# Layer norms turned batch by batch inside the attention rounds, and the last MLP begun among the last attention items

### What does this kernel compute?

```python
def _forward(x, xf_1, xf_2, ...):
    res = x
    h = _layer_norm(x, ln1_scale, ln1_offset)
    x = res + _cross_attention(h, xf_1, wq1, bq1, wk1, bk1, wv1, bv1, wo1, bo1, bias_k1, bias_v1)
    res = x
    h = _layer_norm(x, ln2_scale, ln2_offset)
    x = res + _cross_attention(h, xf_2, wq2, bq2, wk2, bk2, wv2, bv2, wo2, bo2, bias_k2, bias_v2)
    h = _layer_norm(x, ln_mlp_scale, ln_mlp_offset)
    h = jax.nn.gelu(h @ w_fc1 + b_fc1, approximate=False) @ w_fc2 + b_fc2
    return x + h
```

### Which lines change?

- The norm of half of the tokens is cut into two batches of two tiles. Batch `b` is normalised in the item before, and turned by four transposes through bank OTHER alone, in items 3 and 4 or 11 and 12.
- The key/query tile of the norm's item no longer waits for the scaled norm; the other tile does.
- First-layer tiles 0 and 1 of the last MLP run in items 14 and 15 of the last round, tile 2 ahead of the last context, tile 3 between the two last output tiles, which both use bank OTHER.
- The last norm's second half is normalised after MLP tile 7 and turned by TensorE between two parts of the second layer.

```diff
-        LATE_NORM, EARLY_NORM = 11, 3
+        TURN_AT = {"first": {3: 2, 4: 3}, "leave": {11: 0, 12: 1}, "enter": {3: 2, 4: 3}, "last": {11: 0, 12: 1}}
+        MLP_AHEAD = {14: 0, 15: 1}
...
-            return ps_proj[:, (KQ_BANK, OTHER_BANK)[k % 2], :]
+            return ps_proj[:, KQ_BANK if k % 2 == 0 or k == 3 else OTHER_BANK, :]
... GpSimd, in the round
+                    if n + 2 in TURN_AT.get(which, {}):
+                        b = TURN_AT[which][n + 2]
+                        first_deviations(norm, b, b if norm == 2 else b + 1)
... ScalarE, in the round
                     if n + 1 < ITEMS or which != "last":
                         exps(it, n + 1)
-                    if half is not None:
-                        norm_scaled(norm, half, 1)
+                    if b_turned is not None:
+                        batch_scaled(norm, b_turned)
...
+                    if b_turned is not None:
+                        batch_hi(norm, b_turned)
                     if n or which != "first":
                         context_hi1(it, which, n - 1)
+                    if which == "last" and n in MLP_AHEAD:
+                        mlp_gelu(MLP_AHEAD[n])
... VectorE, in the round
                     if n or which != "first":
                         context_lo1(it, which, n - 1)
-                    if late and n == LATE_NORM - 1:
-                        normalised(norm, 0)
-                    if early and n == (1 if which == "first" else EARLY_NORM - 1):
-                        normalised(norm, 1)
+                    if n in TURN_AT.get(which, {}):
+                        batch_norm_lo(norm, TURN_AT[which][n])
+                    if n + 1 in TURN_AT.get(which, {}):
+                        batch_normalised(norm, TURN_AT[which][n + 1])
+                    if which == "last" and n in MLP_AHEAD:
+                        mlp_parts(MLP_AHEAD[n])
... VectorE, after the rounds
             rounds(dve, long_round)
+            mlp_parts(2)
             context_lo1(8, "end", -1)
... TensorE
+                def batch_turned(n):
+
+                    L, b = LN[norm], turns[n]
+                    dst = other_bank().rearrange("p (c t) -> p c t", c=DC)
+                    if n - 1 in turns and not has_other(which, n - 1):
+                        pe.wait_ge(L.h32, turned_h32(norm, turns[n - 1]))
+                    else:
+                        other_free(n)
+                    pe.wait_ge(L.norm, 2 * (b + 1))
+                    for c in range(DC):
+                        for t in range(QC):
+                            last = pe.transpose(dst[:, c, t * P:(t + 1) * P], xn[:, 2 * b + t, c * P:(c + 1) * P],
+                                                ident[:, :])
+                    last.then_inc(L.turned, 1)
...
                 for n in range(ITEMS):
                     if n + 2 < ITEMS or which != "last":
                         scores(it, n + 2)
-                    if late and n == LATE_NORM:
-                        norm_tiles(0, n)
-                    if early and n == EARLY_NORM:
-                        norm_tiles(1, n)
+                    if n in turns:
+                        batch_turned(n)
                     transposes(it, n)
                     if has_kq(which, n):
                         kq_tile(n)
+                    if which == "last" and n in MLP_AHEAD:
+                        mlp_first(MLP_AHEAD[n])
... after the rounds
+            mlp_first(2)
             context(8, -1)
-            for n, bank in ((0, kq_bank()), (1, other_bank())):
-                pe.wait_ge(A1.acc, out_count(7, 13))
-                output_tile(8, bank, OTHER_AT[n][1], ITEMS)
+            for n in range(2):
+                if n == 0:
+                    pe.wait_ge(FFN[1].gelu, 2)
+                else:
+                    pe.wait_ge(A1.acc, out_count(8, 0))
+                output_tile(8, other_bank(), OTHER_AT[n][1], ITEMS)
+                if n == 0:
+                    mlp_first(3)
```

More of the change, by code:

```diff
@@ L163, in ps_norm, with turned_h32 @@
                 return ps_score[:, 0, c, :]
-            if s == 4 and half:
-                return (ps_trans, ps_ctx)[c][:, :]
-            return ps_proj[:, (KQ_BANK, OTHER_BANK)[c], :]
+            return (ps_trans, ps_ctx)[c][:, :]
+        def turned_h32(s, b):
+            return 2 * b if s == 2 else 2 * (b + 1)
         def fc2_bank(t):
@@ L333, in xattn_kernel @@
         LAST_UNIT_AT = 2
-        NORM_MLP_AT = {3: 0, 5: 1}
         NB_FC1 = F // P // 2
@@ L617, in long_round, with first_deviations @@
                         output_bias(norm, range(t, t + 2))
-            def first_deviations(s, b):
+            def first_deviations(s, b, count=None):
                 L = LN[s]
-                t0 = 2 * b
+                t0, k = 2 * b, count or b + 1
                 pool.wait_ge(L.stats, 4 * (b + 1))
@@ L625, in first_deviations @@
                                         ALU.add, ALU.mult).then_inc(L.pool, 1)
-                pool.wait_ge(L.pool, b + 1)
+                pool.wait_ge(L.pool, k)
                 nc.gpsimd.tensor_tensor(rstd[:, t0:t0 + 2], vare[:, t0:t0 + 2], half_pow[:, t0:t0 + 2],
@@ L688, in _ @@
             split_lo(7, ROUND_L1A + 1, 6)
-            deviations(4, 1)
+            for b in (2, 3):
+                first_deviations(4, b)
             split_lo(8, ROUND_L1A, 7)
@@ L714, in norm_hi, with batch_scaled, batch_hi @@
                 L = LN[s]
-                act.wait_ge(L.h32, DC * half + c + 1)
+                act.wait_ge(L.h32, (2 * DC if half else 0) + c + 1)
                 nc.scalar.activation(ht_hi[:, c, half * HALF:(half + 1) * HALF], xn_piece(half, c),
                                      ACT.Copy).then_inc(L.hi, 1)
+            def batch_scaled(s, b):
+                L, src = LN[s], other_bank().rearrange("p (c t) -> p c t", c=DC)
+                name = ("ln0a", "ln0b", "ln1a", "ln1b", "ln1c")[s]
+                act.wait_ge(L.turned, b + 1)
+                for c in range(DC):
+                    nc.scalar.activation(xn_batch(b)[:, c, :], src[:, c, :], ACT.Identity,
+                                         scale=col(name + "_w", c), bias=col(name + "_b", c)).then_inc(L.h32, 1)
+            def batch_hi(s, b):
+                L = LN[s]
+                act.wait_ge(L.h32, turned_h32(s, b))
+                nc.scalar.activation(ht_hi[:, :, b * S:(b + 1) * S], xn_batch(b), ACT.Copy).then_inc(L.hi, 1)
             def exps(it, n):
@@ L895, in _, with mlp_gelu, ffn @@
             exps(0, 0)
[L897 to L909, removed]
+            def mlp_gelu(k):
+                N = FFN[1]
+                act.wait_ge(N.fc1, k + 1)
+                if k >= 2:
+                    act.wait_ge(N.lo, k - 1)
+                else:
+                    act.wait_ge(A1.v_lo_odd if k % 2 else A1.v_lo, 8 * (NT // 2) + SEED)
+                nc.scalar.activation(tmp[:, k % 2, :], mlp_bank(k), ACT.Gelu,
+                                     bias=col("fc1", k % (F // P))).then_inc(N.gelu, 1)
+            def ffn():
+                for k in range(4, 2 * (F // P)):
+                    if k == F // P:
+                        for c in range(DC):
+                            norm_scaled(4, 1, c)
+                            norm_hi(4, 1, c)
+                    mlp_gelu(k)
             def context_hi1(it, which, m):
@@ L934, in long_round @@
                 for n in range(ITEMS):
-                    half = 0 if late and n == LATE_NORM else 1 if which in ("first", "enter") and n == EARLY_NORM else None
-                    if half is not None:
-                        norm_scaled(norm, half, 0)
+                    b_turned = TURN_AT.get(which, {}).get(n)
                     if n + 1 < ITEMS or which != "last":
                         exps(it, n + 1)
-                    if half is not None:
-                        norm_scaled(norm, half, 1)
+                    if b_turned is not None:
+                        batch_scaled(norm, b_turned)
                     act.wait_ge(A1.turned, it * ITEMS + (n + 1 + SEED))
@@ L955, in long_round @@
                         values_hi(v_count(it, n - 1), OTHER_AT[n - 1][1])
-                    if half is not None:
-                        for c in range(DC):
-                            norm_hi(norm, half, c)
                     if which == "leave" and n == 1:
@@ L975, in _ @@
             rounds(act, long_round)
+            mlp_gelu(2)
             context_hi1(8, "end", -1)
+            mlp_gelu(3)
             act.wait_ge(A1.proj, OUT_PROJ[1])
             split_hi(8, ROUND_L1A, 7)
-            ffn(1, ACT.Gelu, "fc1")
+            ffn()
         @block.vector
@@ L1002, in normalised @@
                 L = LN[s]
[L1003 to L1007, removed]
+                dve.wait_ge(LN[s - 1].lo, 2 * (half + 1))
                 dve.wait_ge(L.stats, 8 * (half + 1))
@@ L1012, in normalised, with batch_normalised, batch_norm_lo @@
```

(70 more changed lines are left out.)

### What did one profiled run look like?

The page is one execution under the profiler, slowest core; times in us unless marked ns, Lnnn a source line. Parts: engine busy times, 40 slices in busy tenths (PEclk is TensorE's granted clock), DMA queues, the critical chain, the costliest instruction groups (busy, mean ns, idle before and its releaser), DMA issues.

```text
span 867.3 us, 18203 instructions
## 1 busy us (share of the span) xinstructions
PE 814.3 (94%) x6128; PEld 727.4 (84%) x6128; DVE 598.8 (69%) x1169; ACT 532.3 (61%) x1227; POOL 374.4 (43%) x597
## 2 busy tenths in 40 slices
PE   5789988988999999999999899999999999997898
PEld 5667777767899999999999797999999999997688
DVE  5777776365777667776777777776776777767754
ACT  3566464644776676667666666666676676766431
POOL 3462231644453435436354645534354353444600
PEclk9999999999999999999999999999999999999999
DMA  5530001100010001001020100110010010101000
GB/s 171 200 94 2 2 2 38 50 2 0 14 50 20 31 14 50 24 12 48 24 99 13 50 25 13 50 37 26 25 50 25 12 36 24 38 14 37 1 25 25
DMA packets 18073, 31.89 MB, mean 37 GB/s; under 512 B 2513, under 2 KB 6098, under 8 KB 17746
## 3 DMA queue, kind: packets, MB, share of 16 engines
q1 hardware_dynamic: 17138, 26.77, 10.2%
q10 hardware_dynamic: 864, 4.19, 1.4%
HBM read 29.91 MB, written 1.05 MB: 36 GB/s over the span
## 4 chain that ended last, share of the span: by engine, by line
PE 76%; DVE 10%; ACT 4%; issue 4%; SPq 2%; POOL 2%; DMA 1%; DVEq 0%; ACTq 0%; POOLq 0%
PE ps_proj L1446 15%; PE ps_proj L1447 15%; PE ps_proj L1448 15%; PE ps_trans L1471 6%; PE ps_score L1446 4%; PE ps_score L1448 4%; PE ps_score L1447 4%; PE ps_ctx L1446 3%; PE ps_ctx L1447 3%; PE ps_ctx L1448 3%; DVE shift L1133 2%; DVE xn L1011 1%; DVE stats L995 1%; PE ps_score L1571 1%; DMA w_raw<-in_weights 1%
## 5 line engine op out<-in xcount | busy, mean ns | idle before, releaser
L552 POOL TENSOR_SCALAR probs<-probs,rden 128x257 f32<-128x257 f32 x256 | 120.8, 486 | 312.3 <-DVE rden L1032 311.4
L943 ACT ACTIVATE pt_hi<-ps_trans 128x512 fp32r<-128x512 f32 x128 | 76.8, 600 | 74.5 <-PE ps_trans L1471 73.9
L725 ACT ACTIVATE probs<-ps_score,nmax 128x257 f32<-128x257 f32 x256 | 118.4, 472 | 0.9 <-issue 0.8
L1389 DVE TENSOR_TENSOR pt_lo<-ps_trans,pt_hi 128x512 fp32r<-128x512 f32 x128 | 88.2, 689 | 26.0 <-ACT pt_hi L943 25.0
L523 POOL TENSOR_TENSOR w_lo<-w_raw,w_hi 128x512 fp32r<-128x512 f32 x72 | 96.7, 1350 | 16.3 <-ACT w_hi L701 16.3
L1446 PE MATMUL ps_proj<-ht_hi,w_lo 128*128 128x512 f32 (+1 forms) x192 | 79.7, 415 | 9.6 <-DVE ht_lo L1020 4.8
L1026 DVE TENSOR_REDUCE nmax<-ps_score 128x2 f32<-128x514 f32 x128 | 86.6, 677 | 0.0
L1219 DVE SCALAR_TENSOR_TENSOR kt_lo<-ps_proj,cols,kt_hi 128x512 fp32r<-128x512 f32 x64 | 48.0, 751 | 55.5 <-ACT kt_hi L821 55.3
L1219 DVE SCALAR_TENSOR_TENSOR qt_lo<-ps_proj,cols,qt_hi 128x512 fp32r<-128x512 f32 x64 | 48.0, 750 | 52.3 <-ACT qt_hi L821 52.3
L821 ACT ACTIVATE qt_hi<-ps_proj,cols 128x512 fp32r<-128x512 f32 x64 | 44.2, 691 | 56.4 <-PE ps_proj L1448 53.0
L821 ACT ACTIVATE kt_hi<-ps_proj,cols 128x512 fp32r<-128x512 f32 x64 | 44.1, 690 | 55.5 <-PE ps_proj L1448 54.5
(11 more groups left out here) (194 smaller groups left out, 2556.1 us busy)
## 6 DMA issues: line engine op xcount, KB each, us to landing
w_raw<-in_weights SPq DMA_DIRECT2D x86, 256.0 KB, 2.8
x_sb<-in_x SPq DMA_DIRECT2D x4, 256.0 KB, 3.2
ct_raw<-in_ctxt SPq DMA_DIRECT2D x4, 256.0 KB, 3.6
vrow<-in_vrows ACTq DMA_DIRECT2D x1, 1024.0 KB, 5.1
vtmp<-in_vrows ACTq DMA_DIRECT2D x1, 1024.0 KB, 7.8
vrow<-in_vrows ACTq DMA_DIRECT2D x1, 768.0 KB, 3.9
xn<-in_vrows ACTq DMA_DIRECT2D x1, 768.0 KB, 5.8
rows<-in_rows SPq DMA_DIRECT2D x1, 640.0 KB, 6.0
```

What stands on the lines that cost most here:

```text
L552: last = nc.gpsimd.tensor_scalar(e, e, rden[:, slot, c:c + 1], 1.0, ALU.mult, ALU.mult)
L725: last = nc.scalar.activation(probs[:, slot, c, 0:KEYS1], score_banks(n, KEYS1)[:, c, :], ACT.Exp, bias=nmax[:, slot, c:c + 1], accum_out= ...
L943: nc.scalar.activation(pt_hi[:, n % 2, :], ps_trans[:, :], ACT.Copy).then_inc(A1.pt_hi, 1)
L1389: nc.vector.tensor_tensor(pt_lo[:, n % 2, :], ps_trans[:, :], pt_hi[:, n % 2, :].bitcast(f32), ALU.subtract).then_inc(A1.pt_lo, 1)
```

### How fast was the old version?

| | |
|---|---|
| time, median of 3 runs | 871.47 us (870.33 to 874.87) |
| the profiled execution's own time | 869.07 us |
| its span | 867.3 us |
| TensorE busy | 814.3 us (94%) |
| VectorE, ScalarE, GpSimd busy | 598.8, 532.3, 374.4 us |
| TensorE busy, 320 to 420 us and 540 to 740 us | 100% |
| TensorE busy, 780 to 825 us | 35.7 of 45 us |
| share of TensorE in the chain that ended last | 76% |

### Did it help?

The edit hardly moved the run time (-0.31%).

| | before | changed |
|---|---|---|
| time, median of 20 runs each | 869.94 us | 867.41 us |
| ratio, 95% interval | | 0.9969 (0.9956 to 0.9983) |
| span of the profiled execution | 867.3 us | 865.2 us |
| TensorE's holes after 800 us, without those of the four norms of the rounds | 4.95 us | 0.99 us |
| TensorE's holes around the four norms of the rounds | 10.30 us | 13.30 us |

The change made the kernel 0.3% faster: 2.5 us by the medians, 2.7 us by the ratio (1.5 to 3.8 us by its interval). Expected was 865.0 us, 6.5 us less than the median of the three runs at hand when the forecast was made (871.47 us).

The account below looks back on a forecast made before the run. TensorE was taken to bound the rounds, so only its waits could be won: 2.7 + 4 + 1.4 + 1.5 + 0.8 - 3.5 = about 6.9 us. Predicted 865.0 us, range 861.5 to 869.5 us.

Parts of the forecast that it names:

- the likeliest case: Whole kernel: faster by over 0.5%, chance 0.72; within 0.5% had 0.23, slower by over 0.5% had 0.05.
- MLP tiles ahead, 4 us: After 800 us: MLP tiles 0 to 3 and VectorE's freed list win back 4 of 4.9 us of TensorE's holes.
- Waits that go, 1.5 us (the scaled norm): Rounds "leave", "enter", "first": the key/query tile's half-microsecond wait for the scaled norm goes, 1.5 us won.
- 0.8 us (other waits on the norm's parts): At the norms: other TensorE waits on the norm's high and low parts go, 0.8 us won.
- First transposes 1.4 us sooner: Norms of "leave" and "last": two tiles and earlier deviations start transposes about 1.4 us sooner in each.
- the clock kept up: Norm of round "last": a shorter hole keeps TensorE's granted clock up, sparing about 1.3 us of slowed transposes.
- New wait at the second batch: Items 12 and 4: TensorE waits for VectorE's split and normalising, 0.5 to 1.5 us in four rounds, 3.5 us lost.
- The way to the other side: Items 4, 12, 15: TensorE waits for probabilities' parts behind new work, all won is lost, 873 us; slower's chance 0.05.

### Why was the prediction right in its range and wrong in half of its sum?

Forecast was 865.0 us from 871.47 us, by a sum of 6.9 us won (which gives 864.6 us); the kernel gained about 2.5 us (869.94 to 867.41 us, ratio 0.9969). The time fell within the forecast range of 861.5 to 869.5 us, but the likeliest case was faster by over 0.5%, and that did not happen. There is luck in the hit: the three runs that the forecast started from lay 1.5 us above the median of twenty, so that the time was missed by 2.4 us where the gain was missed by over 4 us, and the range was 8 us wide.

**The main cause of the outcome.** The MLP part won everything. With the norms turned by halves as before and only the MLP part kept, the kernel took 866.02 us against 870.66 us (ratio 0.9931); with the batch turning alone it took 872.27 us against 869.13 us (1.0024, interval 1.0002 to 1.0046). The turning gave back part of the gain, because TensorE now stands still before each of the eight turns of a batch, until VectorE, which is behind with its list, has normalised the batch and emptied the bank. That is 12.4 us in all, or 13.3 us with the scores' wait behind the last norm, where the kernel before stood for 10.3 us around its four norms.

**MLP tiles ahead, 4 us: right.** The tail's holes fell from 4.95 to 0.99 us. The part alone measured a gain of 0.45% to 0.93% (3.9 to 8.1 us); in its trace the tail's holes are 3.3 us shorter, so they do not account for all of it.

**Waits that go, 1.5 us (the scaled norm) and 0.8 us (other waits on the norm's parts): right, the second too small.** The key/query tile's half microsecond for the scaled norm went in three rounds. The waits for the norm's low part, 0.77 us in each of "leave" and "enter", went too, 1.54 us.

**First transposes 1.4 us sooner in "leave" and "last", and the clock kept up, 4.1 us: this step failed.** The holes went from 1.83 to 2.44 us and from 3.21 to 3.31 us. I halved the 2.21 us that VectorE took to normalise four tiles, but part of that was the wait for GpSimd's weight split (the first tile took 1.25 us, the others 0.40 us): four tiles without a split beside them took 1.38 us, two take 0.73 us, and two beside a split took 1.77 us. So halving the work saved 0.45 us and not 1.1. The deviations computed an item earlier, which I counted as a gain, pushed GpSimd's splits back by 0.96 us (from 785.81 to 786.77 us), onto VectorE's split of the values, which then took 1.80 us, not 0.73 us, and made VectorE 0.9 us later against TensorE. With those two GpSimd instructions put behind the splits, the kernel took 864.86 us (0.9926 of before, against 0.9969 of the whole change) and both holes were 1.0 us shorter; with the next split also held back until the batch was normalised, it took 862.38 us (0.9891), and the holes were 0.49 and 1.37 us. And I missed that the turn goes through bank OTHER alone (the bank of values and output tiles), which VectorE empties only behind the normalising: 0.5 us more in "leave". Before, the first four transposes went to bank KQ and needed the normalised tiles (`xn`) only. The account for "leave" closes: VectorE 0.92 us later, less 0.37 without the wait for the deviations, less 0.46 for the shorter `xn`, and 0.52 for the bank, gives 0.61 us, as measured. In "last", where TensorE waits for `xn` and not for the bank, 0.91 less 0.37 less 0.44 gives the 0.10 us measured.

**New wait at the second batch, 0.5 to 1.5 us in each round, 3.5 us in all: right in kind, too small.** It measured 1.30, 1.27, 1.26 and 0.98 us, 4.8 us. The first turn of round "first" was not priced; it waits 1.34 us for `xn`, where the old turn had waited 0.22 us, since the batch is normalised an item later. Nor was that of "enter", whose hole fell from 0.90 to 0.47 us. With each turn moved behind the item's key/query tile, and ScalarE's scaling of the batch moved back with it, the kernel took 861.17 us against 870.66 us (0.9871): where the turn stands among the instructions was worth more than the whole change.

**The sum over again, from the two traces.** 3.96 us in the tail, 1.5 and 1.54 us of waits gone, 0.43 us in "enter" and 0.17 us at the scores are won; 0.61 and 0.10 us at the first turns of "leave" and "last", 4.81 us at the second turns and 1.12 us in "first" are lost. That leaves 1.0 us, and not the 6.9 us of the forecast.

**The granted clock.** I took it that a shorter hole would keep it at 1.00, for 1.3 us of the 4.1 us. No run bears this out: it fell to 0.73 behind the hole of 3.31 us in the changed kernel's profile, and stayed at 1.00 behind one of 3.30 us in a second profile of the same kernel, where it fell to 0.78 behind the hole of 2.42 us in "leave" instead; and with both changes to GpSimd's splits it fell to 0.66 behind holes of 1.37, 0.95 and 0.98 us.

**The way to the other side** (VectorE and ScalarE carry the new work ahead of the probabilities' parts, TensorE waits for these in items 4, 12 and 15, and all is given back, 873 us) did not happen. TensorE does wait in items 4 and 12, but for the batch and its bank at the turn, which the forecast had priced by itself; no hole of the changed kernel ends with a part of the probabilities, and item 15 has none. The 872.27 us of the turning alone are a kernel without the MLP part.

What stays open: the holes after 190 us sum to 20.5 us before and 19.3 us after, a difference of 1.2 us, where the medians differ by 2.5 us. The two profiled spans differ by 2.1 us (867.3 and 865.2 us), and 0.8 us of that arises ahead of anything that the change touches: one and the same matmul, behind the same wait of 3.2 us, starts at 196.81 us before and at 196.06 us after. With it the two profiles nearly agree with their holes. Whether the rest of the difference between the medians is such scatter between executions, the clock among it (0.98 and 0.99 in 0 to 190 us), was not shown.

### What carries over to other kernels?

Before halving a duration, look for what ran beside it: an instruction that is long only because it waited for a neighbour does not shrink with its work. When small instructions move on one engine, see which long ones they shift, and onto what of the engine that shares with it. Put a step that waits for a late engine behind work that is ready, and check every resource it needs (here the bank) for the place in the late engine's list where it comes free.

### What did the runs show of the hardware?

- A small shift of start times decides how long VectorE waits. A GpSimd split of 128x512 that started 0.04 us before VectorE's two-input split held it up from 0.68 to 1.80 us; where VectorE's instruction fell between two GpSimd splits it took 0.71 us and the pair of splits 2.99 us.
- To start 0.04 us before a GpSimd split was no help to `xn` (792.81 and 792.85 us): its first tile took 1.45 us, its second 0.4 us, and the split 1.26 us. A small GpSimd instruction was running when the tile began and ended 0.06 us later. That the tile waited for this one and then for the split behind it fits the lengths and is inferred.
- The granted clock behind a hole varies from one execution to the next, 0.73 and 1.00 behind holes of 3.3 us of the same kernel.
- Spans of single profiles can rank two kernels the wrong way round: with GpSimd's deviations behind the splits the profiled span was 861.2 us and the median time 864.86 us; with the next split held back as well, 864.3 us and 862.38 us.
